# Product tiles, kb rows and table visits of a state-space kernel shared out anew over four engines

**Profiler page.** One profiled execution on the slowest core, in us unless ns is written; L12 is line 12 of the kernel. 1 busy time (PEld: TensorE's weight loads), 2 busy tenths in 40 slices (PEclk: granted clock), 3 DMA queues, 4 the chain that ended last, 5 costly groups with the idle time before them and its releaser, 6 DMA issues. The chain is left out here.

```text
span 332.1 us, 5241 instructions
## 1 busy us (share of the span) xinstructions
PE 273.4 (82%) x1672; PEld 211.1 (64%) x1672; DVE 243.2 (73%) x419; ACT 266.1 (80%) x513; POOL 227.4 (68%) x229
## 2 busy tenths in 40 slices
PE   5896699679987698899786998779778789977694
PEld 5654457366674587666535888656577677667474
DVE  2703857718565588975578999998999999984266
ACT  3159999999999999999999799999883999400230
POOL 2272557928575559999773788999828998937612
PEclk9999699979999799999999899999979989979789
DMA  7406003300211300403300303031202015000101
GB/s 204 139 8 255 2 0 128 127 8 7 121 54 75 104 23 1 136 0 129 118 10 0 126 3 136 2 126 26 103 0 108 23 16 176 0 0 3 33 0 34
DMA packets 8912, 21.28 MB, mean 64 GB/s; under 512 B 1259, under 2 KB 6357, under 8 KB 6837
## 3 DMA queue, kind: packets, MB, share of 16 engines
q1 hardware_dynamic: 8180, 20.07, 17.5%
q10 hardware_dynamic: 704, 0.87, 1.0%
HBM read 19.63 MB, written 1.31 MB: 63 GB/s over the span
## 5 line engine op out<-in xcount | busy, mean ns | idle before, releaser
L483 POOL TENSOR_TENSOR hC<-hst,crep 128x1024 f32<-128x1024 f32 x61 | 148.2, 2439 | 55.8 <-DVE hst L865 37.7
L639 ACT ACTIVATE bxT<-uT,bT 128x256 f32<-128x256 f32 x240 | 102.6, 503 | 0.0
L865 DVE TENSOR_TENSOR_SCAN hst<-dA,bx 128x512 f32<-128x512 f32 x64 | 74.8, 1207 | 31.5 <-PE bx L895 26.4
L865 DVE TENSOR_TENSOR_SCAN hst<-dA,carry,bx 128x512 f32<-128x512 f32 x64 | 77.5, 1261 | 15.9 <-PE bx L895 7.9
L895 PE MATMUL bx<-ident,bxT 128*128 128x128 f32 x512 | 73.3, 285 | 18.7 <-ACT bxT L639 13.8
L651 ACT ACTIVATE dA<-delta,aneg 128x512 f32<-128x512 f32 x128 | 85.3, 718 | 0.1
L895 PEld LDWEIGHTS bx<-ident,bxT 128*128 128x128 f32 x512 | 60.3, 147 | 36.9 <-ACT bxT L639 20.3
L1070 PE MATMUL yT<-ident,hC 128*128 128x128 f32 x512 | 70.9, 285 | 3.1 <-ACT ysb L604 3.1
L1070 PEld LDWEIGHTS yT<-ident,hC 128*128 128x128 f32 x512 | 61.9, 148 | 10.2 <-issue 8.2
L500 ACT ACT_TABLE_LOAD x27 | 34.6, 1283 | 4.2 <-issue 2.9
L997 PE MATMUL side<-xT,wkg 128*128 128x512 f32 (+1 forms) x62 | 29.4, 587 | 4.6 <-DVE xt L839 2.4
(11 more groups left out here) (151 smaller groups left out, 332.0 us busy)
## 6 DMA issues: line engine op xcount, KB each, us to landing
crep<-bc_scr SPq DMA_DIRECT2D x16, 1024.0 KB, 4.7
xt<-in_L_attn_a_x_dram SPq DMA_DIRECT2D x4, 256.0 KB, 5.4
out_dram<-xt SPq DMA_DIRECT2D x3, 256.0 KB, 6.3
crep<-in_L_attn_a_conv_w_dram ACTq DMA_DIRECT2D x1, 512.0 KB
wkg<-in_L_attn_b_W_ugg_dram SPq DMA_DIRECT2D x1, 384.0 KB, 4.0
win<-_L_attn_a_in_proj_w_dram ACTq DMA_DIRECT2D x1, 256.0 KB, 3.4
out_dram<-xt SPq DMA_DIRECT2D x2, 128.0 KB, 1.8
bc_scr<-pj SPq DMA_DIRECT2D x3, 64.0 KB, 4.6
```

The lines of the kernel that those rows point to most:

```text
L483: nc.gpsimd.tensor_tensor(hC[:, s % N_HC], hst[:, s % N_H], crep[:, q % N_CREP, s % PER_CREP, :].unsqueeze(1).broadcast_to([128, H, CT]), ...
L639: last = nc.scalar.activation(bxT[:, t % N_BXT, j, :], uT[:, par, j, :], ACT.Copy, scale=bT[:, par, j, n:n + 1])
L865: nc.vector.tensor_tensor_scan(out=hst[:, s % N_H, h, :], data0=dA[:, s % N_DA, h, :], data1=src, initial=0.0 if first else carry[:, n, h: ...
```

**Starting point.**

| what | value |
|---|---|
| time, median of 2 runs | 334.0 us (332.85 to 335.14) |
| the profiled execution, its own time | 333.86 us |
| its span in the trace | 332.1 us |
| mean granted TensorE clock | 0.943 |
| TensorE busy | 273.4 us, 82% |
| ScalarE busy | 266.1 us, 80% |
| VectorE busy | 243.2 us, 73% |
| GpSimd busy | 227.4 us, 68% |
| table loads of ScalarE | 27, 34.6 us |

**Reference program.**

```python
x = x + mamba(layernorm(x))          # x is (2, 1024, 128), float32
x = x + ffn(layernorm(x))            # ffn: x @ sign(weight).T
x = x + gated(layernorm(x))
x = x + ffn(layernorm(x))

def mamba(x):                        # 256 inner channels, 16 states
    x_in, res = split(x @ in_proj_w + in_proj_b, 2)
    xc = silu(conv_b + sum(shifted(x_in, k) * conv_w[k] for k in range(4)))
    d_raw, Bm, Cm = split(xc @ x_proj_w + x_proj_b, 3)
    delta = softplus(d_raw @ dt_proj_w + dt_proj_b)
    dA = exp(delta[..., None] * -exp(A_log))
    dBx = (delta * xc)[..., None] * Bm[:, :, None, :]
    h = scan(h * dA + dBx)           # over the 1024 tokens
    y = sum(h * Cm, over states) + xc * D_skip
    return y * silu(res) @ out_proj_w + out_proj_b

def gated(x):
    xn = rms_scale * x / (norm(x) / sqrt(128) + eps) * split_scale
    K = sigmoid(xn @ W_K)
    u, g_in, g_out = split(xn @ W_ugg, 3)
    u = u * sigmoid(g_in) * (1 - K)
    out = scan(out * shifted(K) + u) # over the tokens
    return out * sigmoid(g_out) @ W_out + x
```

**Modification.** VectorE makes one product tile (the first) in 21 steps. GpSimd makes one tile in 12 steps and two in 15, 42 in place of 16, so that ScalarE makes 193 of the 256 in place of 240. GpSimd also makes every `kb` row; ScalarE made those of the first three chunks. VectorE makes `hC` in one step in place of three. The two halves of each silu have one slot (`sx`, `sr`), as have those of softplus (`sp`). The turned rows that shared `xT` have three buffers of their own, `x1t`, `xst` and `x3t`. The norms of chunks 2 to 4 of the input are made in one go, and the row buffers are indexed through `packed`, which with chunks of 512 tokens gives the same layout. All the slots are other numbers; three of the new tables, those of stage 1 of the later chunks, stand for all.

```diff
 N_CREP, PER_CREP = 2, 4
 LAG = 4
 AHEAD = 3
-POOL_STEPS = (0, 6, 9, 10, 11, 19, 20, 21, 25, 33, 34, 35, 36, 41, 48, 52)
-VECTOR_STEPS = (46, 56, 63)
+AHEAD_V = 2
+POOL_STEPS = (0, 1, 3, 4, 7, 8, 10, 11, 12, 13, 14, 18, 19, 20, 22, 24, 25, 26, 27, 28, 30, 31, 33, 37, 40, 45, 53)
+POOL2_STEPS = (1, 3, 5, 8, 9, 13, 17, 18, 21, 23, 28, 29, 31, 40, 54)
+TURNV_STEPS = (0, 2, 4, 8, 9, 10, 12, 16, 18, 19, 22, 23, 24, 27, 32, 33, 34, 38, 40, 42, 46)
+VECTOR_STEPS = (63,)
...
 def by_pool(s):
 
-    return s in POOL_STEPS
+    return (s in POOL_STEPS) + (s in POOL2_STEPS)
 
 
 def pooled(s):
 
-    return sum(by_pool(i) for i in range(s + 1))
+    return sum(by_pool(i) > 0 for i in range(s + 1))
+
+
+def turned_by_vector(s):
+
+    return s in TURNV_STEPS
+
+
+def turned_v(s):
+
+    return sum(turned_by_vector(i) for i in range(s + 1))
 
 
...
-S1 = dict(
-    stats=-43, rstd=-73, xln=-47, xb=-40, xlnp=-45, xlnT=-40, xc0=-38, sx0=-32, xc1=-35, sx1=-32, res0=-32, sr0=-27,
-    res1=-28, sr1=-23, proj=-27, pj=-22, bTp=-21, bT=-19, dt0=-20, sp0=-17, dt1=-20, sp1=-17, u=-14, uTp0=-13,
-    uT0=-9, uTp1=-11, uT1=-3)
...
+A2 = dict(
+    stats=-48, rstd=-47, xln=-48, xb=-44, xlnp=-72, xlnT=-107, xc0=-36, xc1=-35, sx=-28, res0=-34, res1=-33, sr=-28,
+    proj=-31, pj=-27, bTp=-25, bT=-24, dt0=-26, dt1=-28, sp=-21, u=-24, uTp0=-20, uTp1=-21, uT0=-14, uT1=-16)
+A3 = dict(
+    stats=-46, rstd=-41, xln=-71, xb=-63, xlnp=-55, xlnT=-49, xc0=-47, xc1=-49, sx=-38, res0=-38, res1=-48, sr=-33,
+    proj=-34, pj=-32, bTp=-32, bT=-29, dt0=-32, dt1=-32, sp=-28, u=-28, uTp0=-18, uTp1=-14, uT0=-13, uT1=-12)
+A4 = dict(
+    stats=-49, rstd=-46, xln=-87, xb=-85, xlnp=-46, xlnT=-41, xc0=-42, xc1=-41, sx=-37, res0=-35, res1=-35, sr=-31,
+    proj=-29, pj=-27, bTp=-28, bT=-25, dt0=-23, dt1=-23, sp=-21, u=-21, uTp0=-15, uTp1=-14, uT0=-8, uT1=-9)
...
-        xT = sb("xT", [128, CT])
+        x1t = sb("x1t", [128, CT])
+        xst = sb("xst", [128, CT])
+        x3t = sb("x3t", [128, CT])
...
-                    if f"tk{h}" in now and c == NCH - 1:
+                    if f"tk{h}" in now:
                         pool.wait_ge(s_tk[h], p + 1)
-                        pool.wait_ge(s_kc, c)
-                        nc.gpsimd.tensor_scalar(kb[:, h, 1 + t0:1 + t1], tk[:, h, t0:t1], 0.5, 0.5, ALU.mult,
+                        if c:
+                            pool.wait_ge(s_kc, c)
+                        nc.gpsimd.tensor_scalar(kb[:, h, 1 + t0:1 + t1], packed(tk, c)[:, h, t0:t1], 0.5, 0.5, ALU.mult,
                                                 ALU.add).then_inc(s_k[h], 1)
 
             def step(s, half):
                 a = s + AHEAD
-                if half == 0 and by_pool(a):
+                if half == 0 and 0 <= a < STEPS and by_pool(a):
                     ca, n = a // NS, a % NS
-                    pool.wait_ge(s_uT, 2 * (ca + 1))
+                    pool.wait_ge(s_uT, turned_through(ca + 1))
                     pool.wait_ge(s_bT, s1_through(ca))
                     if a >= N_BXT:
                         pool.wait_ge(bx_ready, 2 * (a - N_BXT) + 2)
-                    nc.gpsimd.tensor_scalar(bxT[:, a % N_BXT, TJ - 1, :], uT[:, ca % 2, TJ - 1, :],
-                                            bT[:, ca % 2, TJ - 1, n:n + 1], 0.0, ALU.mult, ALU.add).then_inc(bxP_done, 1)
+                    for j in range(tiles_of(ca) - by_pool(a), tiles_of(ca)):
+                        last = nc.gpsimd.tensor_scalar(bxT[:, a % N_BXT, j, :], uT[:, ca % 2, j, :],
+                                                       bT[:, ca % 2, j, n:n + 1], 0.0, ALU.mult, ALU.add)
+                    last.then_inc(bxP_done, 1)
...
-                    if f"sx{h}" in now:
+                    if "sx" in now:
                         act.wait_ge(s_xcp[h], p + 1)
                         if p == 0 and h == 0:
                             act.wait_ge(s_bias, 1)
                             act.wait_ge(s_vec, 1)
-                        if c >= N_XC:
-                            act.wait_ge(s_yg, c - N_XC + 1)
+                        if c >= N_XC and h == 0:
+                            act.wait_ge(s_yg, before(c - N_XC + 1))
                         table_set("silu_and_others")
-                        nc.scalar.activation(xc[:, c % N_XC, h, t0:t1], plan["1", p, f"xc{h}"][:, 0:n], ACT.Silu,
+                        nc.scalar.activation(packed(xc[:, c % N_XC], c)[:, h, t0:t1], plan["1", p, f"xc{h}"][:, 0:n], ACT.Silu,
                                              bias=hcb[:, h:h + 1]).then_inc(s_xc[h], 1)
-                    if f"sr{h}" in now:
+                for h in range(H):
+                    if "sr" in now:
                         act.wait_ge(s_resp[h], p + 1)
-                        if c >= N_SRES:
-                            act.wait_ge(s_yg, c - N_SRES + 1)
+                        if c >= N_SRES and h == 0:
+                            act.wait_ge(s_yg, before(c - N_SRES + 1))
                         table_set("silu_and_others")
-                        nc.scalar.activation(sres[:, c % N_SRES, h, t0:t1], plan["1", p, f"res{h}"][:, 0:n], ACT.Silu,
+                        nc.scalar.activation(packed(sres[:, c % N_SRES], c)[:, h, t0:t1], plan["1", p, f"res{h}"][:, 0:n], ACT.Silu,
                                              bias=vec[:, R_INR + h:R_INR + h + 1]).then_inc(s_sres[h], 1)
...
-                    if f"sp{h}" in now:
+                    if "sp" in now:
                         act.wait_ge(s_dtp[h], p + 1)
                         if c >= 2:
                             act.wait_ge(s_u, s1_through(c - 2))
                         table_set("softplus")
-                        nc.scalar.activation(delta[:, par, h, t0:t1], plan["1", p, f"dt{h}"][:, 0:n], ACT.Softplus,
+                        nc.scalar.activation(packed(delta[:, par], c)[:, h, t0:t1], plan["1", p, f"dt{h}"][:, 0:n], ACT.Softplus,
                                              bias=vec[:, R_DTB + h:R_DTB + h + 1]).then_inc(s_delta[h], 1)
...
-                            if name == "k" and c < NCH - 1:
-                                act.wait_ge(s_tk[h], p + 1)
-                                nc.scalar.activation(kb[:, h, 1 + t0:1 + t1], tk[:, h, t0:t1], ACT.Copy, scale=0.5,
-                                                     bias=0.5).then_inc(s_k[h], 1)
...
-                    for j in range(TJ - by_pool(s)):
+                    for j in range(turned_by_vector(s), tiles_of(c) - by_pool(s)):
...
+            def turn_tile(a):
+
+                if 0 <= a < STEPS and turned_by_vector(a):
+                    c, n = a // NS, a % NS
+                    dve.wait_ge(s_uT, turned_through(c + 1))
+                    dve.wait_ge(s_bT, s1_through(c))
+                    if a >= N_BXT:
+                        dve.wait_ge(bx_ready, 2 * (a - N_BXT) + 2)
+                    nc.vector.tensor_scalar(bxT[:, a % N_BXT, 0, :], uT[:, c % 2, 0, :], bT[:, c % 2, 0, n:n + 1], None,
+                                            ALU.mult).then_inc(bxV_done, 1)
...
                 if h == 0:
                     keep_last(s - 1)
+                    turn_tile(s + AHEAD_V)
...
                         pe.wait_ge(bxP_done, pooled(t))
+                    if turned_by_vector(t):
+                        pe.wait_ge(bxV_done, turned_v(t))
```

More of the change, by code:

```diff
@@ L89, with s2, before, turned_through @@
     (n, n) for n in "op x1p ffn1 xsp gi0 gi1 u0 u1 k0 k1 go0 go1 wo x3p ffn2".split()]
-S1_PARTS = [(0, 0, TJ // 2), (0, TJ // 2, TJ)] + [(c, 0, TJ) for c in range(1, NCH)]
+S1_PARTS = [(0, 0, 2), (0, 2, 4), (1, 0, 4), (2, 0, 4), (3, 0, 4)]
+PARTS = [(0, 0, 4), (1, 0, 4), (2, 0, 4), (3, 0, 2), (3, 2, 4)]
 def s1(p):
-    c, j0, _ = S1_PARTS[p]
-    at = S1 if c >= 2 else S1_EARLY if c else S1_FIRST
-    return {name: 2 * NS * c + at[name] + (SKEW if j0 else 0) for name in at}
+    return {name: 2 * NS * S1_PARTS[p][0] + at for name, at in AT1[p].items()}
+def s2(p):
+    return {name: 2 * NS * (PARTS[p][0] + 1) + at for name, at in AT2[p].items()}
 def s1_through(c):
     return sum(cp <= c for cp, _, _ in S1_PARTS)
[L109 to L120, removed]
+def before(c):
+    return sum(cp < c for cp, _, _ in PARTS)
+def turned_through(c, q=-1):
+    return sum((tiles_of(cp) + 1) // 2 for cp in range(c)) + q + 1
+def stage2_first(c):
+    return [p for p, part in enumerate(PARTS) if part[0] == c][0]
+def kept_before(c):
+    return NS * sum(not ends_batch(cp) for cp in range(c))
+BEGIN, END = min(min(s1(p).values()) for p in range(len(S1_PARTS))), max(max(s2(p).values()) for p in range(len(PARTS)))
 def stage1_at(p, g):
@@ L241, in bank_plan @@
                 uses = [("2", p, use) for p in range(len(PARTS)) for task, use in S2_USES if s2(p)[task] == g]
-                uses += [("1", p, use) for p in range(len(S1_PARTS)) for task, use in S1_USES if s1(p)[task] == g]
+                uses += [("1", p, use) for p in range(len(S1_PARTS)) for task, use in S1_USES if s1(p).get(task) == g]
                 for use in uses:
```

(112 more changed lines are left out.)

340 lines of the change are left out of this document (184 added, 156 removed).

**Forecast.** ScalarE was taken to bound 32 to 182 us (TensorE next after the change) and VectorE 182 to 284 us, then a drain with no engine full. The sum was 334 - 13 - 2 = 319 us, range 310 to 330 us.

**Outcome.** Change in run time: +1.4%.

The changed kernel takes 340.77 us (median of 11 runs, 335.79 to 344.27) against 334.77 us for the kernel before (10 runs). The ratio is 1.0141, with an interval of 1.0094 to 1.0188: about 5 us slower, where 15 us less were forecast. That is a change within 2%, to which the prediction gave a chance of 0.13. Every ratio in this text is one of fast runs alone, those at most 1.5% above the fastest of the same kernel, against runs of the kernel before from the same session, so it is not the quotient of the medians printed beside it (the fast runs of the changed kernel have a median of 339.5 us). The profiled execution took 339.48 us, its span is 337.7 us. The clock alone doesn't explain it: the changed kernel's two runs at a granted clock of 0.944 and 0.946 had spans of 337.4 and 334.1 us, and seven runs of the kernel before at 0.942 to 0.944 had spans of 328.8 to 332.4 us.

A forecast was written before the change was run, and what follows sets the result against it.

The forecast's parts named there:

- VectorE takes 17 at roughly 0.3 us: From 32 to 182 us, VectorE takes 17 more product tiles at an estimated 0.3 us each and reaches about 108 us.
- ScalarE is full, so lightening it shortens the stretch: From 32 to 182 us, ScalarE falls from 149.05 to about 120 us busy; the stretch takes about 137 us, 13 saved.
- cut 29 us to 13: From 32 to 182 us, four engines feeding one another in order won't all fill, so 13 us saved, not 29.
- one table load leaves the start, and the drain keeps its work: Start and the last 48.10 us, a drain with no engine full: one table load fewer, drain work unchanged; nothing counted.
- VectorE loses two hC products, 2 us less: From 182 to 284 us, VectorE loses two 2367 ns hC products, gains four tiles: about 3.5 us less, 2 counted.
- The named way to the other side: GpSimd's tiles late behind hC products, TensorE waiting some 0.5 us for each of 42: near 345 us; slower by over 2%: 0.05.

**Why the prediction was wrong.**

The forecast was 319 us with 310 to 330 as its range; the kernel took 340.77 us, and the sign was wrong too. Ratios below are to the time of the kernel before; the changed kernel stands at 1.0141.

**Main cause.** The kernel became slower because the product tiles on VectorE wait for GpSimd, and VectorE's scans stand behind them. The 21 tiles took 29.3 us, 1398 ns each, where the fastest took 325 ns; one took 7.80 us, through four GpSimd instructions in a row. With these tiles (all but the first) made in the same steps by an instruction that reads `uT` in SBUF and, as a second operand that it ignores, a bank of PSUM, each took 446 to 481 ns and the ratio went from 1.0141 to 0.9937, that is 6.8 us. With the tiles given back to ScalarE it went to 0.9993. Either edit takes away the whole loss. TensorE, which can fill a bank of `bx` only when the scan has read it, waited 4.5 us for scans before the change, 23.2 us in the changed kernel and 11.9 us with the tiles on ScalarE. Neither edit brings the forecast gain: without the waits the kernel took 332.4 and 333.8 us, so some 13 of the 15 us that were forecast are missing for other reasons, those of the second and third steps below.

**The failed step: "VectorE takes 17 at roughly 0.3 us".** These are the tiles of the stretch in which ScalarE was full. The 0.3 us is near what instructions of the same form and size took ahead of the first scan, while GpSimd was idle:

```profile
L700 DVE TENSOR_SCALAR wout<-wout 128x256 f32<-128x256 f32 x1 | 0.3, 286 | 0.0
```

That price holds while GpSimd is not in the way. The kernel before had signs of the other one. On VectorE `tgo<-tgo,tgi`, with both operands in SBUF, and its three `hC` products (shortest, median and longest ns) were:

```profile
L818 DVE SCALAR_TENSOR_TENSOR tgo<-tgo,tgi x10: 424/684/1605, 178.1 to 325.0; 128x512 f32<-128x512 f32 x6, 128x256 f32<-128x256 f32 x4
L873 DVE TENSOR_TENSOR hC<-hst,crep x3: 1224/2923/2954, 220.2 to 283.5; 128x1024 f32<-128x1024 f32 x3
```

The same product took 1.22 us once and 2.9 us twice, while GpSimd was busy for 68% of the span. The Trainium skill, page "SBUF — State Buffer", section "Who interferes with whom", says that VectorE and GpSimd share one pair of SBUF ports, which VectorE needs for a two-port form of `tensor_scalar` or for two SBUF inputs against a GpSimd instruction that reads SBUF, and that whichever issues first has the pair for the whole of its instruction. The trace agrees in which forms wait (1398 ns against 471 ns on average for the same tile) and which don't (the scans with `bx` in PSUM, 1205 to 1261 ns on average before and after). It goes further in how long: a waiting tile stood through four of GpSimd's instructions, not through one.

**The step "ScalarE is full, so lightening it shortens the stretch".** The counts were right: 193 tiles, 20 table loads (27 before), 30.3 us less work on ScalarE. One term was a little too large: the forecast took 500 ns for each tile that left, but tiles overlap, and 134 of them kept ScalarE busy for 57.3 us, 0.43 us each, so that 40 come to 17 us and not 20. The step from load to time was not borne out. With only the new division of the work (tiles on VectorE and GpSimd), all slots left where they were, ScalarE lost 15.9 us of work in the first two chunks and they got 3.5 us shorter. With 26 tiles moved to GpSimd alone, slots as they were, ScalarE lost 10.0 us there, the chunks got no shorter (132.17 us against 129.62, in a run above the median) and the kernel was 0.8% slower. The rest of ScalarE's time turned into waits: in those chunks it was busy for 128.87 of 129.62 us before and for 112.99 of 126.12 with the new division. No engine was full there then; behind ScalarE, TensorE stood at 109.25. The forecast had cut 29 us to 13 because engines feed one another in order, and that was too little.

**The step "one table load leaves the start, and the drain keeps its work".** The redrawn slots moved work from the drain to the last two chunks' steps and from the first two chunks' steps to the start, and the forecast counted nothing for either. In the changed kernel the first scan came 8.1 us later, the last two chunks took 9.9 us more and the drain 6.0 us less. The kernel with the new slots and no tile on VectorE shows what that is worth without the waits: its first two chunks are 14.7 us shorter than those of the kernel before (114.92 against 129.62), even more than the 13 forecast, and its drain 5.8 us shorter, but its start is 9.2 us longer and its last two chunks 9.8 us longer. In sum 1.5 us of the span are left. Part of that is the same work in another place: TensorE's busy time fell by 8.8 us in the first two chunks and rose by 10.8 us in the start. Moving the second chunk's stage 1 back, so that the first scan came 8.0 us earlier, didn't help: the kernel took 342.9 us.

**The step "VectorE loses two hC products, 2 us less".** It did lose them. With both put back into the changed kernel without VectorE's tiles the time was 334.4 us against 333.8 (ratios 1.0072 and 0.9993). The direction was right, at 0.8% with intervals that overlap (1.0018 to 1.0125 and 0.9958 to 1.0028), but the stretch as a whole got 9.9 us longer.

**The named way to the other side** was GpSimd making its tiles late behind its 2.4 us products, so that TensorE waits for each of the 42, at 345 us. In the trace of the changed kernel no instruction waits for a tile of GpSimd's, and its 42 tiles have a median of 484 ns. The wait for GpSimd was the cause, but on another path: VectorE's own tiles waited, with no semaphore between them. That 345 us is closer to 340.77 than the forecast is chance, and its sum doesn't come out either: 42 waits of 0.5 us are 21 us, which with the lost 13 us on top of 319 make 353.

**What stays open.** The last two chunks take 130.7 us in the new slots without any tile on VectorE, against 120.9 us before. GpSimd's load there isn't the reason, since 3.1 us less of it gave 134.1 us. In the old slots with the same tiles on GpSimd they took 123.5 us (in a run above the median), so most of the difference comes with the new slots and what was changed along with them (paired visits, place of the `kb` rows, joined norms). Which of these it is, no run shows. Nor does one show why the first two chunks got no shorter in the old slots when ScalarE lost 10.0 us of work; TensorE was busy there for 111.48 us at a granted clock of 0.90, against 108.61 at 0.93.

**What to carry to other kernels.**

Before work goes to VectorE beside a busy GpSimd, look in the trace for the spread of its instructions of that form: where the longest is a multiple of the shortest at one shape, the short one is the wrong price. The same product by the instruction with its second operand in PSUM took 0.47 us on average in place of 1.40. An engine that is busy 99% of a stretch is not thereby the only limit of it: when 15.9 us of its work left, the stretch gave back 3.5, and when 10.0 left, nothing. That its work stands in one fixed order with that of the other engines is the likely reason, argued and not shown. And a stretch that gets shorter proves nothing by itself: here 14.7 us came out of one while 19.0 went into its neighbours.

**What was not expected of the hardware.**

A waiting VectorE instruction did not get in between GpSimd instructions that follow one another: the tile that the trace starts at 151.62 us, under another GpSimd instruction, ended at 159.42 us, after two `hC` products, one product tile and a third `hC` product. The same happened to the gate product of the second chunk (two of these instructions take 5.70 us together; the median of this line is 0.67 us), again behind GpSimd work that ran without a gap. VectorE, then GpSimd, of the changed kernel:

```profile
233.90 5.70 DVE L902 SCALAR_TENSOR_TENSOR tgi<-tk,tgi 128x512 f32<-128x512 f32 x2
```

```profile
227.93 7.02 POOL L561 TENSOR_TENSOR hC<-hst,crep 128x1024 f32<-128x1024 f32 x3
234.90 0.65 POOL L539 TENSOR_SCALAR kb<-tk 128x512 f32<-128x512 f32 x1
235.48 2.39 POOL L561 TENSOR_TENSOR hC<-hst,crep 128x1024 f32<-128x1024 f32 x1
237.81 0.65 POOL L539 TENSOR_SCALAR kb<-tk 128x512 f32<-128x512 f32 x1
```

The trace counts all of it as busy time of VectorE, so VectorE looks fuller than it is: 266.8 us with the waits and 247.8 us with the same work in the other form.
